# A three-layer attention kernel: other orders of work in the first and last slots, and the context loaded ready transposed

### Which function is being tuned?

```python
def _L0_xcond_ref(x_q, x_kv, t_vec, ...):       # layer 0: x attends to the context
    xq = _ada_ln(x_q, t_vec, Wss_q, bss_q);  xkv = _ada_ln(x_kv, t_vec, Wss_kv, bss_kv)
    q = xq @ Wq + bq;  k, v = xkv @ Wkv + bkv
    return x_q + (softmax(q k / 4) v) @ Wp + bp

def _L1_xcond_ref(x, t_emb, context, ...):
    sh_sa, sc_sa, g_sa, sh_ff, sc_ff, g_ff = silu(t_emb) @ adaln_w + adaln_b
    xm = _ln(x) * (1.0 + sc_sa) + sh_sa         # layer 1: x attends to itself
    x = x + g_sa * (attend(xm @ qkv_w + qkv_b) @ sa_proj_w + sa_proj_b)
    xn = _ln(x)                                 # layer 2: x attends to the raw context
    x = x + attend(xn @ q_w + q_b, context @ kv_w + kv_b) @ ca_proj_w + ca_proj_b
    xm = _ln(x) * (1.0 + sc_ff) + sh_ff         # MLP, 256 -> 1024 -> 256
    return x + g_ff * (gelu(xm @ fc1_w + fc1_b) @ fc2_w + fc2_b)
```

### What does the change do?

The context comes transposed from memory (`ctx_T`, an input prepared ahead of the launch), and TensorE's `transpose_context` and ScalarE's `context_copy` go. In thin slots, those below 16 and from 192 on, TensorE takes the projections of q, k and v first, the transposition of the inputs ahead of the transposed scores, and the attention ahead of the second half of fc1 or fc2; ScalarE follows. The weights of layers 1 and 2 and of the MLP are loaded in other slots, and the gates one slot later, at its end.

```diff
+        def thin(slot):
+            return slot < 16 or slot >= STEP * B
...
+            def load_context(n):
+                after(sp, v_done[2], n - 1)
+                sp.dma_start(crT[n % 2][:, :, :], a["ctx_T"][n].rearrange("(t p) q -> p t q", p=P)).then_inc(crT_loaded[n % 2], 16)
...
-                if single(3, slot) is not None:
-                    load_gate(single(3, slot))
+                if single(8, slot) is not None:
+                    load_context(single(8, slot))
...
+                if single(4, slot) is not None:
+                    load_gate(single(4, slot))
...
                 if slot == 0:
                     load_weight(w_o[0][:, :, :], weight_loads[3][1], wo0_loaded)
+                    for tile, ap in weight_loads[4:6]:
+                        load_weight(tile[:, :, :], ap, w1_loaded)
+                if slot == 2:
+                    pool.wait_ge(s_done[0], 1)
+                    for tile, ap in weight_loads[6:8]:
+                        load_weight(tile[:, :, :], ap, w1_loaded)
                 if slot == 3:
                     pool.wait_ge(m_padded[0], 16)
-                    for tile, ap in weight_loads[4:8]:
-                        load_weight(tile[:, :, :], ap, w1_loaded)
-                if 6 <= slot < 10:
-                    tile, ap = weight_loads[slot + 2]
+                    for t in range(KT):
+                        load_weight(w_fc1[:, t:t + 1, :], fc1[t * P:(t + 1) * P, :], wfc_loaded)
+                    for tile, ap in weight_loads[8:10]:
+                        load_weight(tile[:, :, :], ap, w2_loaded)
+                if slot in (5, 6):
+                    tile, ap = weight_loads[slot + 5]
...
+            def copied_between_gelus(slot):
+                return thin(slot) and task_fc1(slot) is not None and task_d(slot) is not None
...
-                if task_n(slot):
+                if task_n(slot) and not copied_between_gelus(slot - 1):
                     attention_copy(slot - 1, *task_n(slot))
...
                     gelu(task_fc1(slot), 0)
+                    if copied_between_gelus(slot):
+                        attention_copy(slot, *task_d(slot))
                     gelu(task_fc1(slot), 1)
...
+                if thin(slot) and task_b(slot):
+                    project_kq(slot, *task_b(slot))
+                    project_v(slot, *task_b(slot))
                 if task_c(slot):
                     scores(slot, *task_c(slot))
...
-                if task_b(slot):
+                if not thin(slot) and task_b(slot):
                     project_kq(slot, *task_b(slot))
                 if task_a(slot):
                     project_out(slot, *task_a(slot))
-                if task_i(slot + 1) is not None:
-                    transpose_context(slot, task_i(slot + 1))
...
+                if thin(slot) and task_i(slot) is not None:
+                    transpose_inputs(slot, task_i(slot))
                 if task_d(slot):
                     scores_transposed(slot, *task_d(slot))
...
                 if task_a(slot):
                     transpose_x(slot, *task_a(slot))
+                if thin(slot) and task_d(slot):
+                    attend(slot, *task_d(slot))
                 if task_fc1(slot) is not None:
                     fc1(slot, task_fc1(slot), 1)
                 if task_fc2(slot) is not None:
                     fc2(slot, task_fc2(slot), 1)
-                if task_d(slot):
+                if not thin(slot) and task_d(slot):
                     attend(slot, *task_d(slot))
```

More of the change, by code:

```diff
@@ L155, in build @@
         c_in = ring(2, "c_in", [P, D])
-        crT = ring(5, "crT", [P, KT, P])
+        crT = ring(2, "crT", [P, KT, P])
         xb = ring(6, "xb", [P, D])
@@ L225, in build @@
         t0_done = sem("t0_done")
-        tc_done = sem("tc_done")
         t0_copied = sem("t0_copied")
-        tc_copied = sem("tc_copied")
         o_gated = sem("o_gated")
@@ L238, in build @@
         xc_loaded = sems("xc_loaded", 2)
+        crT_loaded = sems("crT_loaded", 2)
         gate_loaded = sems("gate_loaded", 5)
@@ L292, in build @@
         N_W = 16 * 4
+        N_WFC = 16 * (KT + 4)
         (EXP_COND, COND_PLUS_1, COND_INVERTED, SILU_READY, SILU_TRANSPOSED, SILU_COPIED) = range(1, 7)
@@ L381, in _ @@
                     store_gates()
-                if single(3, slot) is not None:
-                    load_gate(single(3, slot))
+                if single(8, slot) is not None:
+                    load_context(single(8, slot))
                 n = single(1, slot)
                 if n is not None and n + 2 < B:
-                    sp.wait_ge(tc_done, n + 1)
                     sp.wait_ge(in_h_ready, n + 1)
@@ L419, in load_weights @@
                     load_weight(w_o[0][:, :, :], weight_loads[3][1], wo0_loaded)
+                    for tile, ap in weight_loads[4:6]:
[4 more added lines that the diff above has]
+                        load_weight(tile[:, :, :], ap, w1_loaded)
                 if slot == 3:
                     pool.wait_ge(m_padded[0], 16)
-                    for tile, ap in weight_loads[4:8]:
-                        load_weight(tile[:, :, :], ap, w1_loaded)
-                if 6 <= slot < 10:
-                    tile, ap = weight_loads[slot + 2]
-                    load_weight(tile[:, :, :], ap, w2_loaded)
[L427 to L432, removed]
+                    for t in range(KT):
[4 more added lines that the diff above has]
+                    tile, ap = weight_loads[slot + 5]
+                    load_weight(tile[:, :, :], ap, w2_loaded)
+                if slot in (8, 9, 10, 11):
+                    t = 2 * (slot - 8)
+                    load_weight(w_fc2[:, t:t + 2, :], fc2[t * P:(t + 2) * P, :], wfc_loaded)
             def input_rstd(n):
@@ L505, in inputs_copy @@
                 last_op.then_inc(t0_copied, 1)
[L507 to L510, removed]
             def transposed_copy(slot, n, l):
@@ L561, in gelu @@
                 last_op.then_inc((gelu_a_done, gelu_done)[half], 1)
-            context_copy(0)
             for slot in range(SLOTS):
-                if task_n(slot):
+                if task_n(slot) and not copied_between_gelus(slot - 1):
                     attention_copy(slot - 1, *task_n(slot))
@@ L568, in _ @@
                     kq_copy(slot, *task_b(slot))
-                if task_i(slot + 1) is not None:
-                    context_copy(task_i(slot + 1))
+                if thin(slot) and task_i(slot) is not None:
+                    inputs_copy(slot, task_i(slot))
                 if task_d(slot):
                     exps(slot, *task_d(slot))
-                if task_i(slot) is not None:
+                if not thin(slot) and task_i(slot) is not None:
                     inputs_copy(slot, task_i(slot))
@@ L804, in project_kq @@
                 if l == 2:
-                    pe.wait_ge(tc_copied, n + 1)
+                    pe.wait_ge(crT_loaded[n % 2], 16 * (n // 2 + 1))
                 y0_free(slot)
-                for c0, w, tile in ((0, w_q[l], src), (D, w_k[l], (cT, src, crT[n % 5])[l])):
+                for c0, w, tile in ((0, w_q[l], src), (D, w_k[l], (cT, src, crT[n % 2])[l])):
                     for m in range(KT):
@@ L815, in project_v @@
                 y2_free(slot)
-                src = (cT, xT[(slot - 1) % 2], crT[n % 5])[l]
+                src = (cT, xT[(slot - 1) % 2], crT[n % 2])[l]
                 for t in range(KT):
@@ L849, in transpose_inputs @@
                 last_op.then_inc(t0_done, 1)
[L851 to L856, removed]
             def transpose_x(slot, n, l):
@@ L866, in attend @@
                 after_task(pe, att_copied, last(task_d, slot - 1))
-                if last(task_i, slot + 1) is not None:
-                    pe.wait_ge(tc_copied, last(task_i, slot + 1) + 1)
                 for e, done in ((0, exp_a_done), (1, exp_b_done)):
@@ L902, in fc2 @@
                     last_op.then_inc(fc2_done, 1)
-            transpose_context(-1, 0)
             for slot in range(SLOTS):
@@ L919, in _ @@
                 if slot == 16:
-                    pe.wait_ge(wfc_loaded, N_W)
+                    pe.wait_ge(wfc_loaded, N_WFC)
+                if thin(slot) and task_b(slot):
+                    project_kq(slot, *task_b(slot))
+                    project_v(slot, *task_b(slot))
                 if task_c(slot):
@@ L929, in _ @@
                     project_out(slot, *task_a(slot))
-                if task_i(slot + 1) is not None:
-                    transpose_context(slot, task_i(slot + 1))
-                if task_b(slot) and slot % STEP != 0:
+                if not thin(slot) and task_b(slot) and slot % STEP != 0:
                     project_v(slot, *task_b(slot))
+                if thin(slot) and task_i(slot) is not None:
+                    transpose_inputs(slot, task_i(slot))
                 if task_d(slot):
                     scores_transposed(slot, *task_d(slot))
-                if task_i(slot) is not None:
```

(4 more changed lines are left out.)

### What did one profiled run look like?

One profiled execution on the slowest core, in us unless ns is written; L12 is line 12 of the kernel. 1 busy time (PEld: TensorE's weight loads), 2 busy tenths in 40 slices (PEclk: granted clock), 3 DMA queues, 4 the chain that ended last, 5 costly groups with the idle time before them and its releaser, 6 DMA issues.

```text
span 1967.3 us, 61472 instructions
## 1 busy us (share of the span) xinstructions
PE 1869.7 (95%) x23882; PEld 1600.4 (81%) x23882; DVE 1470.7 (75%) x2584; ACT 1291.1 (66%) x2751; POOL 578.2 (29%) x986
## 2 busy tenths in 40 slices
PE   5789999999999999999999999999999999999986
PEld 5578888888888888888888888888888888888865
DVE  3567877777777777787787787778878887877642
ACT  2357766766766766767776776667677766766642
POOL 2222333223323232232233333233332333332210
PEclk9789999999999999999999999999999999999978
DMA  5343333333333333333333333333333333333210
GB/s 184 106 135 95 106 115 97 93 109 95 95 109 98 97 105 98 96 109 100 93 108 113 100 98 107 101 97 107 113 101 93 106 110 99 104 107 95 71 37 25
DMA packets 188127, 198.04 MB, mean 101 GB/s; under 512 B 49921, under 2 KB 170689, under 8 KB 187713
## 3 DMA queue, kind: packets, MB, share of 16 engines
q1 hardware_dynamic: 174256, 164.46, 27.6%
q0 software_dynamic: 13584, 29.65, 4.3%
HBM read 61.10 MB, written 11.80 MB: 37 GB/s over the span
## 4 chain that ended last, share of the span: by engine, by line
PE 89%; DMA 4%; issue 2%; DVE 2%; ACT 1%; SPq 1%; POOL 0%; ACTq 0%; DVEq 0%; POOLq 0%
PE ps_y L810 20%; PE ps_y L890 13%; PE ps_y L900 12%; PE ps_x L837 10%; PE ps_y L874 9%; PE ps_y L825 8%; PE ps_y L818 7%; PE ps_x L795 6%; DMA qp<-q 3%; PE ps_y L861 2%; PE ps_y L847 1%; DVE nm L646 1%; PE ps_y L855 1%; SPq L340 0%; ACT q L533 0%
## 5 line engine op out<-in xcount | busy, mean ns | idle before, releaser
L646 DVE TENSOR_REDUCE nm<-ps_x 128x16 f32<-128x2048 f32 x192 | 439.9, 2291 | 119.2 <-PE ps_x L795 119.0
L541 ACT ACTIVATE prob<-ps_x 128x1024 f32<-128x1024 f32 x384 | 372.4, 1022 | 200.6 <-PE ps_x L837 200.6
L638 DVE RECIPROCAL rsum<-o_sum 128x256 f32<-128x256 f32 x192 | 334.9, 1744 | 19.0 <-DMA o_sum<-att 19.0
L467 POOL DMA_DIRECT2D o_sum<-att x192 | 110.7, 576 | 717.7 <-ACT o_sum L551 703.9
L533 ACT ACTIVATE q<-ps_y,cols 128x128 f32<-128x128 f32 x384 | 120.0, 364 | 251.3 <-PE ps_y L810 251.3
L890 PE MATMUL ps_y<-mlpT,w_fc 128*128 128x128 f32 x2048 | 266.0, 285 | 0.9 <-ACT mlpT L490 0.9
L890 PEld LDWEIGHTS ps_y<-mlpT,w_fc 128*128 128x128 f32 x2048 | 248.5, 198 | 9.3 <-ACT mlpT L490 1.3
L900 PE MATMUL ps_y<-w_fc,hT 128*128 128x256 f32 x1024 | 248.0, 386 | 1.9 <-ACT hT L559 1.5
L837 PEld LDWEIGHTS ps_x<-qp,kp 17*128 17x128 f32 x6144 | 193.0, 189 | 69.6 <-issue 69.5
L837 PE MATMUL ps_x<-qp,kp 17*128 17x128 f32 x6144 | 229.9, 287 | 5.6 <-DVE nm L646 2.6
L810 PE MATMUL ps_y<-xT,w_q 128*128 128x128 f32 x1536 | 227.4, 292 | 4.0 <-ACT cT L490 2.9
(11 more groups left out here) (89 smaller groups left out, 2807.0 us busy)
## 6 DMA issues: line engine op xcount, KB each, us to landing
gate<-gates_scratch SPq DMA_DIRECT2D x64, 512.0 KB, 3.9
qp<-q SPq DMA_DIRECT2D x192, 128.0 KB, 2.2
kp<-k SPq DMA_DIRECT2D x192, 128.0 KB, 2.2
o_sum<-att POOLq DMA_DIRECT2D x384, 64.0 KB, 2.2
qp<-q SPq DMA_DIRECT2D x192, 112.0 KB, 2.3
kp<-k SPq DMA_DIRECT2D x192, 112.0 KB, 2.3
x_in<-in_x SPq DMA_DIRECT2D x64, 128.0 KB, 2.1
c_in<-in_ctx SPq DMA_DIRECT2D x64, 128.0 KB, 2.4
```

Of the source, the lines that this page charges most:

```text
L541: nc.scalar.activation(prob[:, :, 2 * e:2 * e + 2, :], x_of[:, :, 2 * e:2 * e + 2, :], ACT.Exp, scale=SCALE).then_inc(done[l], 1)
L638: nc.vector.reciprocal(flat(rsum[:, :, :]), o_and_sum[:, 1, :]).then_inc(sum_inverted[l], 1)
L646: nc.vector.tensor_reduce(nm[slot % 2][:, 0:H].rearrange("p (c g) -> p g c", g=G), x_of, AX.X, ALU.max, negate=True).then_inc(max_done[l], 1)
```

### How fast was the old version?

| | before |
|---|---|
| time, median of 3 runs | 1972.71 us (1967.52 to 1978.34) |
| time of the profiled execution | 1969.15 us |
| its span in the profile | 1967.3 us |
| TensorE busy in matmuls | 1869.7 us (95%) |
| VectorE busy | 1470.7 us (75%) |
| ScalarE busy | 1291.1 us (66%) |
| 900 to 1000 us: TensorE, VectorE, ScalarE busy | 99.16, 80.42, 71.54 us |
| 30 to 60 us: TensorE busy, granted clock | 17.62 of 30 us, 0.74 |
| 100 to 150 us: the same | 43.08 of 50 us, 0.89 |
| 1850 to 1900 us: the same | 45.26 of 50 us, 0.83 |
| 1900 to 1935 us: the same | 23.99 of 35 us, 0.78 |

### Did it help?

The kernel needs nearly the same time, 0.31% more.

| | before | after |
|---|---|---|
| time, median of 17 runs | 1972.73 us (1964.66 to 1983.66) | 1980.93 us (1972.96 to 1985.30) |
| time of the profiled execution | 1969.15 us | 1977.81 us |
| its span | 1967.3 us | 1976.0 us |
| start to the start of slot 16 | 145.5 us | 166.0 us |
| slots 16 to 191 | 1695.1 us | 1680.9 us |

The ratio after to before is 1.0031, with a 95% interval of 1.0016 to 1.0046: slightly slower. The lower three rows cut the two profiled spans at the first matmul of slot 16 and at that of slot 192. They say at once where the time went: the unchanged slots gained 14.2 us, the emptying ones lost 2.5 us, and the filling ones lost 20.4 us. The sum, +8.7 us, is the difference of the spans.

The account below looks back on a forecast made before the run. TensorE was taken to set the pace for most of the time, busy 99.16 of 100 us. The terms -12.8 - 3 + 5 - 3 = -14 us took 1972.7 to 1959 us, 8 times in 10 between 1946 and 1970.

Parts of the forecast that it names:

- the context's transpositions: Steady slots on TensorE: removing the two transposes gains 0.22 us per period over about 58 full periods, 12.8 us.
- the queries' and keys' longer way to the scores: Filling slots: projections first shorten the scores' 9.6 us of waits for queries and keys, 3 us back.
- that the transposed scores would wait for the row maximum in three or four slots: Filling and emptying slots: scores close before the transposed scores wait for the row maximum, losing about 5 us.
- The prediction's two terms for the projections: Filling and emptying slots: 3 us won by queries and keys earlier, 5 us lost waiting for the row maximum.
- The prediction's own strongest way to slower: Some twelve filling and emptying slots: scores behind projections delay each by 2 us, 24 against 16 saved, about 1981 us.
- the attention ahead of the MLP's second half: Near the end, on the last sample's path: attention starts some 3 us earlier, half of 6.16 us, gaining 3 us.
- the other load times: At start-up: earlier weight loads meet the start-up transfers, priced at nothing, uncertain by some us.

### Why was the prediction wrong?

The main cause of the measured outcome: in the filling slots (0 to 15) the projections, moved in front of the scores, no longer run under the chain of scores, row maximum, residual and normalization that sets those slots. Slots 10 to 15 grew from 9.5 to 11.7 us each on average, and the start of slot 16 came 20.4 us later, which swallowed the 14.2 us that slots 16 to 191 gained. With the projections of slots 0 to 15 put back and all else left changed, the kernel took 1965.5 us, 0.9958 (0.9935 to 0.9981) of before; with the whole old order in these slots 1958.2 us, 0.9933 (0.9911 to 0.9956).

**Right: the context's transpositions, 12.8 us forecast.** They were 0.22 us in each period of an engine that was 99% busy, and slots 16 to 191 became 14.2 us shorter, 0.24 us for each of 58.7 periods. The six kernels of the experiments, which are the same in these slots, took 1680.2 to 1687.2 us there, so the gain is 8 to 15 us, against the one profile of before (1695.1 us). No wait for the loaded context showed up. No run puts the transpositions back by themselves.

**Right in kind, but swallowed: the queries' and keys' longer way to the scores, 3 us forecast.** The waits of slots 10 and 13 for the queries' transfer, 1.2 and 2.5 us before, are gone, and the longest, in slot 5, fell from 5.85 to 4.13 us. But the filling did not get shorter by it, since another chain of the same slots got longer.

**The step that failed: that the transposed scores would wait for the row maximum in three or four slots, "about 5 us back".** The prediction saw that scores close before the transposed scores would wait for the row maximum, and priced the wait of 1.54 us in a few slots. Three things were mis-sized or left out. The wait itself came in five of slots 10 to 15 and took 7.7 us there. VectorE works in order too: the residual and the normalization stand behind the row maximum, and the transposition of x and the next slot's projections stand behind these. The wait for the normalized x, put at nothing, grew from 4.5 to 9.6 us in the same slots. And the matmuls there ran 4.0 us longer, at a granted clock of 0.81 instead of 0.88. So the price per slot is not one wait but what used to run under the chain. Slot 10 shows it: the chain from scores to the transposition of x took 6.5 us before and 6.2 us after, and the projections ahead of it now take 4.1 us. Five of the six slots grew, by 1.2 to 3.9 us; slot 15 did not. The prediction's two terms for the projections, 3 us won and 5 us lost, came to 2 us lost; putting the projections back was worth 14.3 us in the filling slots and 4.2 us in the emptying ones (from 192 on). That the row maximum is on the path was shown by itself: taken over half the keys in slots 0 to 15, it is 1.06 us shorter, and slots 10 to 15 are 1.15 us shorter on average.

The prediction's own strongest way to slower, 2 us for each of twelve slots and 1981 us in all, has the mechanism that the runs showed; 1981 us lies in the band within 0.5%, which it gave a chance of 0.28. That its time is the measured one, 1980.9 us, is partly luck: its 24 us stand for the 18.5 us of the projections and for losses by the inputs' transposition, which it did not name. The rows of before could have told the price better: with the distance from scores to the transposition of x in any filling slot, and what ran under it.

**Not priced at all: the inputs' transposition in front of the transposed scores.** In slot 3 ready work stood behind inputs that VectorE had not normalized yet, a wait of 3.8 us, and in later slots nothing was left to run under ScalarE's exponentials: the attention's waits for them grew from 1.0 to 6.1 us. Undone alone, slot 16 came 4.3 us earlier; undone when the projections were back already, 8.8 us earlier.

**Right in sign, about right in size: the attention ahead of the MLP's second half, 3 us forecast.** With the projections behind the scores everywhere, as before, and the attention ahead, the emptying took 124.2 us, against 126.7 before. Put back behind it in a kernel that had the projections in front there, the emptying took 2.7 us longer, of which 1.4 us can be put down to the order. All four are single profiles.

**Right: the other load times, forecast at nothing.** With them kept and the old order in slots 0 to 15, slot 16 started at 143.0 us, against 145.5 before. No run moves these loads alone.

Of the reordering, then, only the attention shows a gain. With the old order in the first 16 slots and the projections behind the scores everywhere, the kernel took 1947.3 us, 0.9870 (0.9852 to 0.9887) of before. Left open: this median is 10.9 us below that of the kernel that still had the projections in front in the emptying slots, and only 4.2 us of that are seen in a stage; and whether VectorE could take the residual ahead of the row maximum, which was not tried.

### What carries over to other kernels?

Where a slot is set by a chain over several in-order engines, measure the distance from its first producer to its last consumer, and see what the busiest engine does in between: that work costs nothing there, and moved in front of the chain it can be paid in full, as in slot 10 here. A list of waits is no price list for a reordering, because a wait is small just when something else covers it. Reorder one thing at a time in slots of this kind: of the three moves here (projections, inputs' transposition, attention) two lost time and one gained.

### What did the runs show of the hardware?

Idle time can be paid twice, once as waiting and once as a lower granted clock behind it. In slots 10 to 15 the granted clock fell from 0.88 to 0.81, and about as many matmuls (580 and 578) took 4.0 us longer beside 9.5 us of added waiting. In slot 11, behind the 4.42 us wait at the end of slot 10, the eight matmuls of the queries' projection took 2.05 us at a granted clock of 0.50, against 1.16 us at 1.00 in slot 17, the two levels of 1.2 and 2.4 GHz. The clock does not follow the idle time strictly: with the old order in these slots and 7.7 us idle it was 0.87, with the projections alone put back and 9.4 us idle 0.91.

How much work runs at the lower level differs between kernels that issue the same instructions in a stretch. The 32 matmuls of the last sample's first MLP product follow the same wait of 0.90 us, and yet took 3.84 us in the changed kernel (granted clock 1.00) and 5.47 us with the projections put back in slots 0 to 15 (0.69):

```profile
1964.12 3.84 PE L895 MATMUL ps_y<-mlpT,w_fc 128*128 128x128 f32 x32 [0.90 <-ACT mlpT L505]
```

```profile
1950.60 5.47 PE L899 MATMUL ps_y<-mlpT,w_fc 128*128 128x128 f32 x32 [0.90 <-ACT mlpT L509]
```

So 1.6 us of a difference between two spans can come from there. The Trainium skill (TensorE: Matmul & The Clock Gate, "Part 1: The HAM clock gate") says that activity releases the throttle, and that the same kernel shows different counts of matmuls at the lower level after its start from run to run. The two rows, from a kernel's end and from two kernels with the same instructions there, show a difference of that kind.
